# Pacing SyncE's tile loads and padding writes by VectorE's norm in a top-1 mixture-of-experts stage

### What does this kernel compute?

```python
x = L0_attn_a_x                                   # (4, 1024, 128)
x = x + attn_a(layernorm(x), ...)                 # causal linear attention
x = x + ffn(layernorm(x), router_W, router_b, W1, b1, W2, b2)
x = x + attn_b(layernorm(x), ...)                 # a decaying scan and a gated mix
x = x + ffn(layernorm(x), router_W, router_b, W1, b1, W2, b2)

def ffn(x, router_W, router_b, W1, b1, W2, b2):   # 8 experts, hidden width 512
    probs = softmax(x @ router_W + router_b)
    gates = one_hot(argmax(probs), 8) * probs     # one expert for each token
    h = relu(einsum('bsd,edf->besf', x, W1) + b1[:, None, :])
    y = einsum('besf,efd->besd', h, W2) + b2[:, None, :]
    return einsum('bse,besd->bsd', gates, y)
```

### What was edited?

Inside a table stage, the first five loads are issued as before; each later one, of slot i, waits until the norm of slot i - 5 is done. Ahead of the third stage, the padding is written only after 14 norms of the layer. The ring wait stays as it was.

```diff
+AHEAD, FILL_AT = 5, 14
...
                     if s == len(STAGES) - 1:
 
                         sp.wait_ge(s_ends[l], 1)
+                        sp.wait_ge(s_xsn, l * ST + FILL_AT)
                         for e in range(E):
                             fill_rows(sp, l, e)
                         sp.wait_ge(s_spare, 2 * 16 * SPARE)
...
                     sp.wait_ge(s_etab[l], 2 * (s + 1))
 
                     sp.wait_ge(s_sent[l][s], 16 * (rows_of_stage(s) + (l == 0 and s == 0)))
-                    for i in stage_slots(s):
+                    for n, i in enumerate(stage_slots(s)):
+                        if n >= AHEAD:
+                            sp.wait_ge(s_xsn, l * ST + i - AHEAD + 1)
                         load_xs(l, i)
```

### What did one profiled run look like?

One profiled execution on the slowest core, in us unless ns is written; L12 is line 12 of the kernel. 1 busy time (PEld: TensorE's weight loads), 2 busy tenths in 40 slices (PEclk: granted clock), 3 DMA queues, 4 the chain that ended last, 5 costly groups with the idle time before them and its releaser, 6 DMA issues.

```text
span 317.1 us, 7748 instructions
## 1 busy us (share of the span) xinstructions
PE 286.6 (90%) x2177; PEld 250.3 (79%) x2177; DVE 243.6 (77%) x1012; ACT 182.7 (58%) x545; POOL 235.3 (74%) x330
## 2 busy tenths in 40 slices
PE   7898999999898999999998996988799999999960
PEld 7476767766598999999973785866698999999950
DVE  4968998989777977777735899887978877777740
ACT  3865555432298876777611853642397877666720
POOL 4945288878638888888764866888878888888760
PEclk9999999999799999999999998999899999999995
DMA  6999501011412463421108001011422463331000
GB/s 188 243 352 194 58 27 36 26 34 46 106 34 67 122 111 95 113 73 41 33 0 257 11 1 34 19 44 34 97 68 69 129 114 104 93 81 43 29 6 1
DMA packets 32522, 25.64 MB, mean 81 GB/s; under 512 B 6000, under 2 KB 28785, under 8 KB 32480
## 3 DMA queue, kind: packets, MB, share of 16 engines
q1 hardware_dynamic: 27328, 16.51, 22.5%
q0 software_dynamic: 4576, 8.54, 8.2%
q10 hardware_dynamic: 576, 0.10, 0.2%
HBM read 14.57 MB, written 11.53 MB: 82 GB/s over the span
## 4 chain that ended last, share of the span: by engine, by line
PE 53%; DVE 25%; POOL 8%; issue 6%; DMA 3%; ACT 2%; POOLq 0%; DVEq 0%; SPq 0%
PE pair L1512 20%; PE pair L1498 14%; PE bank L1498 6%; DVE stats L811 5%; POOL sorted L495 3%; PE bank L1488 2%; POOL rstd L457 2%; DVE rows L913 2%; PE pair L1364 2%; DVE sc L1001 1%; PE pair L1291 1%; DVE rows L816 1%; PE pair L1336 1%; PE pair L1347 1%; POOL rows L469 1%
## 5 line engine op out<-in xcount | busy, mean ns | idle before, releaser
L495 POOL DMA_INDIRECT sorted<-rows,place x64 | 66.7, 1043 | 27.0 <-issue 19.3
L1512 PE MATMUL pair<-w2s,hT 128*128 x624 | 82.5, 276 | 0.5 <-issue 0.5
L1512 PEld LDWEIGHTS pair<-w2s,hT 128*128 128x128 f32 x624 | 75.6, 192 | 0.9 <-issue 0.9
L1498 PE MATMUL pair<-xsT,w1s 128*128 128x128 f32 x432 | 60.8, 278 | 0.9 <-ACT xsT L750 0.9
L1498 PEld LDWEIGHTS pair<-xsT,w1s 128*128 128x128 f32 x432 | 54.7, 194 | 1.6 <-issue 1.0
L674 ACT COPY w1s<-w1all 128x516 f32 x78 | 49.4, 635 | 2.8 <-DVE etab L1088 1.9
L1160 DVE SCALAR_TENSOR_TENSOR ys<-pair,xs 128x128 f32<-128x128 f32 x78 | 27.2, 349 | 26.9 <-PE pair L1512 26.4
L508 POOL DMA_INDIRECT out<-ys,xs x39 | 39.3, 1008 | 8.6 <-issue 4.9
L508 POOL DMA_INDIRECT x_mid<-ys,xs x39 | 39.1, 1002 | 8.3 <-issue 5.1
L750 ACT COPY xsT<-bank 128x128 f32<-128x128 f32 x78 | 20.8, 267 | 42.3 <-PE bank L1488 41.6
L1150 DVE TENSOR_SCALAR hT<-pair,w1s 128x128 f32<-128x128 f32 x112 | 34.4, 345 | 1.4
(11 more groups left out here) (165 smaller groups left out, 510.2 us busy)
## 6 DMA issues: line engine op xcount, KB each, us to landing
xs<-sorted SPq DMA_DIRECT2D x78, 66.0 KB, 1.8
w1all<-in_L_ffn_W_b SPq DMA_DIRECT2D x8, 258.0 KB, 5.8
rows<-in_L_attn_a_x SPq DMA_DIRECT2D x8, 256.0 KB, 4.2
w2s<-in_L_ffn_W SPq DMA_DIRECT2D x8, 256.0 KB, 6.2
rows<-x_mid SPq DMA_DIRECT2D x8, 256.0 KB, 4.7
sorted<-pad SPq DMA_DIRECT2D x30, 66.0 KB, 3.1
sorted<-rows,place POOLq DMA_INDIRECT x64, 2.4
x_mid<-ys,xs POOLq DMA_INDIRECT x39, 2.3
```

The costliest lines, as they stand in the source:

```text
L495: pool.indirect_dma_start(sorted_rows[l], bass.IndirectOffsetOnAxis(ap=place[:, t:t + 1], axis=0), rows[:, t, :], None).then_inc(s_sent[l] ...
L1498: mm = nc.tensor.matmul(bank[2 + 2 * half + i % 2][:, c * P:(c + 1) * P], w1s[i % NW][:, f:f + P], xsT[i % NB][:], start=True, stop=True)
L1512: mm = nc.tensor.matmul(bank[6 + i % 2][:, 0:P], hT[i % NB][:, c], w2s[:, bass.ds(e, 1), c, :].rearrange("p o d -> p (o d)"), start=(c == ...
```

### How fast was the old version?

| what | before |
|---|---|
| median of 3 runs | 317.68 us |
| profiled execution, its own time | 318.85 us |
| profiled execution, its span | 317.1 us |
| TensorE matmuls busy in the span | 286.6 us (90%) |
| VectorE / ScalarE / GpSimd busy | 243.6 / 182.7 / 235.3 us |
| chain that ended last, by engine | PE 53%, DVE 25%, POOL 8%, issue 6%, DMA 3%, ACT 2% |
| TensorE busy from 110 to 120 us | 10.00 us of 10.00 |
| TensorE busy from 252 to 262 us | 10.00 us of 10.00 |
| VectorE busy from 110 to 120 us | 7.74 us of 10.00 |
| TensorE busy from 95 to 110 us | 14.17 us of 15.00 |
| DMA share, 95 to 110 / 110 to 120 / 120 to 130 us | 0.34 / 0.57 / 0.41 |
| granted TensorE clock from 87 to 160 us | 1.00 of full speed |

### What happened to the run time?

Run time stayed within half a per cent, up by 0.42%.

| | before | changed |
|---|---|---|
| median | 317.7 us (40 runs) | 319.27 us (40 runs) |
| lowest to highest | 316.2 to 319.72 us | 316.91 to 321.61 us |
| ratio to before, 95% interval | | 1.0042 (1.0027 to 1.0058) |
| profiled execution, its own time / span | 318.85 / 317.1 us | 318.95 / 317.2 us |
| TensorE busy from 120 to 130 us | 10.00 us | 9.69 us |

The change costs 0.42%, about 1.3 us (0.9 to 1.8): small, but clear of the noise. The two profiled executions differ by only 0.1 us of span, so the loss has to be read where it arises.

What follows compares the result with a forecast made beforehand. The prediction took TensorE to bound the expert stages. It added 0.8 us, lost at slot 21 in the first layer, to 317.7 us for 318.5, and predicted 318.4 us, range 316.4 to 320.6.

Steps and rivals of the forecast that it cites:

- the pacing by itself costs nothing: Table-stage loads: five slots ahead of the norm is about 9.5 us, against 1.8 us to land, so pacing alone costs nothing.
- nothing would be gained: Expert stages: fetching tiles later or spreading the bursts takes nothing off the path that sets the end.
- the wait for 14 norms does nothing: Ahead of the padding: this wait is over by the time slot 15's norm ends (113.2 us) and adds nothing.
- The chain to slot 21: SyncE's queue, first layer: padding near 113.5 us, slot 21 loaded about 123.9, landed 125.7; VectorE stands about 1.7 us.
- the padding might land sooner: SyncE's padding ahead of the third stage: written past the sends, it may land sooner and cancel the loss.
- How TensorE is held: Slot 21, first layer: VectorE's relu for slot 19 holds back the second product by some 0.8 us after VectorE's slack.
- The second layer: Slot 21 there: padding and first load 9.0 us apart, tile half a microsecond late, taken up by VectorE's slack.

### Why was the prediction right, and what it missed?

The forecast was 318.4 us, 0.8 us over the kernel before, in a range of 316.4 to 320.6; the measured median is 319.27 us, and the loss of 1.3 us by the ratio (0.9 to 1.8).

**The main cause.** The change costs 0.42% because SyncE is one queue. Slot 20's load now waits for slot 15's norm, the eight padding transfers stand behind it, and slot 21's load waits for their landing. So the first tile of the third table stage reaches VectorE 2.2 us late in the first layer, and TensorE, which has no idle time there, loses 0.94 us. With the pacing taken out of the middle stage alone the kernel took 317.79 us (ratio 1.0001); with the middle stage alone paced 319.29; with all loads paced but the padding issued ahead of slot 17's load, and not held for 14 norms, 317.45 (0.9993); with four loads ahead in place of five 322.02 (1.0122). The kernel before took 318.11 us beside these four.

**That the pacing by itself costs nothing: right.** Five slots of 1.9 us stand against some 2 us to land. With every load paced and the padding moved up the queue no loss was measured (0.9993, 0.9967 to 1.0019).

**That nothing would be gained: right.** The loads in bursts held up nothing that TensorE waited for; no variant ran clearly faster than before, the best at 0.9993 with an interval on both sides of 1.

**That the wait for 14 norms does nothing: right.** In the changed kernel slot 20's load stands ahead of it in SyncE's program and waits for 16 norms. Left out together with the other two stages' pacing, it gave 319.29 us (1.0033) against 319.27 (1.0042) for the whole change.

**The chain to slot 21: right, with two terms short and one long.** The prediction added up slot 15's norm, 0.3 us to the padding, 10.3 us to slot 21's load and 1.8 us to its landing. Padding was predicted from 113.5 us and began at 114.59: 0.3 us was allowed from the norm's end to the first padding transfer, while SyncE took 1.4 (0.5 to slot 20's load at 113.71, 0.9 from there). From padding to slot 21's load it took the 10.3 us of before, and that was 9.6; the prediction had said that the padding might land sooner. Landing took 2.04 us in place of 1.8. The load was predicted at 123.9 us and went out at 124.17, the norm 1.7 us late and was 2.2.

**How TensorE is held: right, and its size partly by luck.** The prediction named VectorE's relu of slot 19, which follows the late norm and holds back the second product. The trace shows the fifth matmul of that product, the first that needs this relu, 0.15 us behind the relu's end, at 127.72 us. In each of the four cases in which TensorE lost time at slot 21 (this kernel's first layer, the first layer with the middle stage alone paced, both layers with four ahead), the next first product starts 0.7 us after the end of that relu; without a late tile it is 2.1 us, so the relu has some 1.4 us to spare. What the prediction left out is a second path out of the same norm, nearly as long: the transposition of slot 21 started 0.31 us late, and the second product 0.38 us later still; between the two TensorE's own queue loaded that slot's table entry (0.33 us). No run separates the two. The loss of 0.94 us in the first layer against the 0.8 predicted hides two misses that cancel: the tile was 2.2 us late for 1.7, and the slack, for which the prediction showed no row, was 1.3 us for the 0.9 that its numbers imply. With its lateness and the measured slack the sum would have been 0.4 us.

**The second layer: right for slot 21, and not all.** Half a microsecond late and no cost, said the prediction. Its own terms (0.3 us to the padding, 9.0 to slot 21's load, 1.8 to the landing) give only 0.1 behind slot 15's norm of the kernel before, which ended at 256.63 us, with slot 21's norm at 267.67. It was 0.7 us late and TensorE lost nothing at that slot, nor at 0.8 us late with the middle stage alone paced (0.01). What was not in the sum is about 0.4 us of the 1.3 measured. In the profiled execution of the changed kernel, slot 9's tile came 0.6 us late in the second layer and TensorE lost 0.31 there. But slot 9's load is not paced, and in two kernels whose first stage is paced too (the middle stage unpaced, and four ahead) it went out 2.8 and 2.9 us after the last send ahead of it, as before (2.8); in this execution it was 4.2. The kernel with the padding issued earlier shows the same wait (0.43 us) and 4.1 us without being slower than before, and both are executions in which the opening of that stage ran at full clock, with TensorE a microsecond further on than in the four other profiles when it came to that tile. So it looks like an effect of when the clock falls, not of the change; this is argued, not shown. The intervals (0.9 to 1.8 us for the change) do not ask for a second cause.

### What carries over to other kernels?

A wait put on one transfer is a wait for everything behind it in the same engine's program: before pacing a queue, look down it for the item with the least slack (here a write whose landing gates the next load), and issue that one ahead of the paced ones. Price such a delay from the trace as lateness minus slack, and read the slack from rows as well: 1.3 us of lateness were free here, and each microsecond beyond came out of the bound engine in full. And when two profiles differ by less than a measured loss, compare the stretch that the change touches, not the spans.

### What did the runs show of the hardware that was not expected?

The mean granted clock at the opening of the second expert stage, 224 to 232 us, was 0.79 in one execution and 1.00 in another of nearly the same program, with the first product of eight matmuls at 2.05 and 1.13 us, the lower (1.2 GHz) and the upper (2.4 GHz) level; TensorE had had short waits of 0.9 and 0.45 us just before in both. Of the six profiled executions four show 0.79 to 0.82 there and two 1.00. The difference of 0.9 us is as large as the effect under study.

Eight padding transfers of 66 KB took SyncE 6.4 to 7.6 us to issue. Where the next load waits for their landing, it followed 8.5 to 10.3 us after their start, and this interval moved by up to a microsecond between kernels at the same place (8.51 us with five ahead, 9.55 with four, second layer). With it slot 21 came 1 us later in the second layer with four ahead than was expected, and that cost 2.4 us for 1.3.

A transposition that came 0.31 us late took 0.94 us out of a TensorE without slack. The second product behind it started 0.49 us after it, and 0.11 us in the kernel before: TensorE's queue had loaded that product's table entry 1.2 us ahead of the transposition in the kernel before, and only when the late tile had come in the changed one (126.62 to 126.95 us). The remaining 0.25 us lie inside that product, whose second half waits for the relu behind the same late norm.
